# Setting scores, values, V projection and the probabilities' turn alternately, in halves, on TensorE

## The edit

On TensorE the scores, the values, the V projection and the turn of the probabilities are each cut into two halves, and the halves are set alternately; the two mask matmuls that open the scores become a step of their own. The MLP's down-projection is split into two matmuls before the values and one behind them. In slots of piece 2 the up-projection comes behind the scores instead of ahead of them, and VectorE subtracts the maxima ahead of the gate product there. ScalarE copies V's second half later, and the swap of V's weights between layers moves with it.

```diff
--- before.py
+++ after.py
@@ -938,13 +938,14 @@
                 for c in range(2):
                     product(pb[:, c, :], j, IN + c * 512).then_inc(proj_k, 1)
 
-            def project_v(n, j, ahead):
+            def project_v(n, j, c, ahead):
                 G = n * NB + j
-                for c in range(2):
-                    if ahead:
-                        pe.wait_ge(rot_q, BASE + 2 * G + 3 + c)
-                        pe.wait_ge(sq_q, BASE + 2 * G + 3 + c)
-                    product(pa[:, c, :], j, 2 * IN + c * 512).then_inc(proj_v, 1)
+                if ahead:
+                    pe.wait_ge(rot_q, BASE + 2 * G + 3 + c)
+                    pe.wait_ge(sq_q, BASE + 2 * G + 3 + c)
+                else:
+                    pe.wait_ge(v_kept, BASE + 2 * G)
+                product(pa[:, c, :], j, 2 * IN + c * 512).then_inc(proj_v, 1)
 
             def turn_qk(n, j, part):
                 G = n * NB + j
@@ -961,20 +962,23 @@
                         mm = pe.transpose(ptr[:, half, c * P:(c + 1) * P], qkr[:, part, s:s + P], ident[:, :])
                     mm.then_inc(qk_turned, 1)
 
-            def scores(n, j):
+            def mask(n, j):
                 G = n * NB + j
                 pe.wait_ge(resid, BASE + G - 1)
                 pe.wait_ge(less, BASE + 2 * G)
-                pe.wait_ge(qk_kept, BASE + 4 * G + 4)
-                if j % 2 == 0 and j > 0:
-                    pe.wait_ge(k_halo, BASE + NB // 2 * n + j // 2)
                 for s in range(2):
                     pe.matmul(psc[:, s, :], identb[:, :], maskt[:, 1 if j == 0 else 0, :], start=True, stop=False,
                               skip_group_check=True)
+
+            def scores(n, j, a):
+
+                G = n * NB + j
+                pe.wait_ge(qk_kept, BASE + 4 * G + 3 + a)
+                if j % 2 == 0 and j > 0:
+                    pe.wait_ge(k_halo, BASE + NB // 2 * n + j // 2)
                 k0 = (j % 2) * P
-                for p in range(CH):
-                    a, pp = p // 4, p % 4
-                    at = (2 * pp + a) * WIN
+                for pp in range(4):
+                    p, at = 4 * a + pp, (2 * pp + a) * WIN
                     for r in range(QUAD):
                         skip = W if j == 0 and r == 0 else 0
                         for s in range(2):
@@ -982,27 +986,30 @@
                                            qT[64 * s:64 * s + 64, p, W * r:W * r + W],
                                            kT[64 * s:64 * s + 64, p, k0 + W * r + skip:k0 + W * r + WIN],
                                            start=False, stop=True, skip_group_check=True)
-                mm.then_inc(scored, 1)
-
-            def turn_p(n, j, turned):
+                if a == 1:
+                    mm.then_inc(scored, 1)
+
+            def turn_p(n, j, s, turned):
+
                 C = n * NB + j
                 pe.wait_ge(p_normed, BASE + C + 1)
                 if turned:
-                    pe.wait_ge(qk_kept, BASE + 4 * C + 8)
+                    pe.wait_ge(qk_kept, BASE + 4 * C + 7 + s)
                 else:
                     pe.wait_ge(o_kept, BASE + 2 * C)
-                for s in range(2):
-                    for i in range(4):
-                        mm = pe.transpose(ptr[:, s, i * P:(i + 1) * P],
-                                          pr[:, s, 2 * i:2 * i + 2, :].rearrange("p a k -> p (a k)"), ident[:, :])
-                    mm.then_inc(p_turned, 1)
-
-            def values(n, j):
+                for i in range(4):
+                    mm = pe.transpose(ptr[:, s, i * P:(i + 1) * P],
+                                      pr[:, s, 2 * i:2 * i + 2, :].rearrange("p a k -> p (a k)"), ident[:, :])
+                mm.then_inc(p_turned, 1)
+
+            def values(n, j, half):
+
                 C = n * NB + j
-                pe.wait_ge(p_kept, BASE + 2 * C + 2)
-                pe.wait_ge(v_placed, BASE + 16 * VROWS * (C + 1))
-                pe.sem_inc(pe_gate, 1)
-                for r in range(QUAD):
+                if half == 0:
+                    pe.wait_ge(p_kept, BASE + 2 * C + 2)
+                    pe.wait_ge(v_placed, BASE + 16 * VROWS * (C + 1))
+                    pe.sem_inc(pe_gate, 1)
+                for r in (2 * half, 2 * half + 1):
                     for pp in range(4):
                         for s in range(2):
                             for a in range(2):
@@ -1049,11 +1056,12 @@
                     pe.matmul(pb[:, 1 - s, :], w1_s[:, s * FC + c, :], xg[:, :], start=True, stop=True)\
                         .then_inc(f_gate if s else f_a, 1)
 
-            def mlp_down(M, t):
-                for c in range(FC):
-                    pe.wait_ge(f_u, BASE + FC * M + FC)
+            def mlp_down(M, t, lo, hi):
+                pe.wait_ge(f_u, BASE + FC * M + FC)
+                for c in range(lo, hi):
                     mm = pe.matmul(pb[:, 0, :], w2_s[:, c, :], u[:, c, :], start=(c == 0), stop=(c == FC - 1))
-                mm.then_inc(f_out, 1)
+                if hi == FC:
+                    mm.then_inc(f_out, 1)
 
             def mlp(k, M, t, part):
                 if k == 0:
@@ -1065,8 +1073,8 @@
                         mlp_up(M, t, 0)
                 elif k == 2:
                     mlp_up(M, t, 1 + part)
-                elif part == 1:
-                    mlp_down(M, t)
+                else:
+                    mlp_down(M, t, *((0, 2) if part == 0 else (2, FC)))
 
             def slot(n, j, ahead=True, body=True, behind=True, feed=True, fed=True, swap=None, fresh=None):
 
@@ -1093,15 +1101,18 @@
                     project_k(na, ja)
                 if body:
                     turn_qk(n, j, 1)
-                    if not ahead:
-                        pe.wait_ge(v_kept, BASE + 2 * G)
+                    mask(n, j)
+                if behind:
+                    turn_p(nc_, jc, 0, body)
+                if body:
+                    scores(n, j, 0)
+                if behind:
+                    turn_p(nc_, jc, 1, body)
+                if body:
                     if j == 0 and fresh is not None:
                         pe.wait_ge(w_v, BASE + fresh + 1)
-                    project_v(n, j, ahead)
-                if behind:
-                    turn_p(nc_, jc, body)
-                if body and k != 2:
-                    scores(n, j)
+                    project_v(n, j, 0, ahead)
+                    scores(n, j, 1)
                 if feed:
                     if ahead:
                         pe.wait_ge(rot_k, BASE + 2 * G + 4)
@@ -1109,10 +1120,12 @@
                     else:
                         pb_clear(pe, before[0], before[1])
                     mlp(k, M, t, 0)
-                if body and k == 2:
-                    scores(n, j)
                 if behind:
-                    values(nc_, jc)
+                    values(nc_, jc, 0)
+                if body:
+                    project_v(n, j, 1, ahead)
+                if behind:
+                    values(nc_, jc, 1)
                 if feed:
                     if j == 6 and fresh is not None:
                         pe.wait_ge(w_mlp, BASE + fresh + 1)
@@ -1192,14 +1205,13 @@
                     act.activation(pT[:, s, :, :].rearrange("p i n -> p (i n)"), ptr[:, s, :],
                                    ACT.Copy).then_inc(p_kept, 1)
 
-            def keep_v(n, j):
+            def keep_v(n, j, c):
                 G = n * NB + j
-                for c in range(2):
-                    act.wait_ge(proj_v, BASE + 2 * G + c + 1)
-                    if c == 0:
-                        act.wait_ge(v_placed, BASE + 16 * VROWS * G)
-                        act.wait_ge(pvd, BASE + 2 * G - 2)
-                    act.activation(v_s[:, j % 2, c * 512:(c + 1) * 512], pa[:, c, :], ACT.Copy).then_inc(v_kept, 1)
+                act.wait_ge(proj_v, BASE + 2 * G + c + 1)
+                if c == 0:
+                    act.wait_ge(v_placed, BASE + 16 * VROWS * G)
+                    act.wait_ge(pvd, BASE + 2 * G - 2)
+                act.activation(v_s[:, j % 2, c * 512:(c + 1) * 512], pa[:, c, :], ACT.Copy).then_inc(v_kept, 1)
 
             def exps(n, j):
                 G = n * NB + j
@@ -1288,16 +1300,13 @@
                 if behind:
                     keep_p(nc_, jc)
                 if body:
-                    keep_v(n, j)
+                    keep_v(n, j, 0)
                 if swap is not None and j == 6:
                     act.wait_ge(w_in, BASE + 16 * LOADS * (swap + 1))
                     act.wait_ge(proj_k, BASE + 2 * G + 4)
                     take_qk(swap)
                     act.wait_ge(rot_k, BASE + 2 * G + 4)
                     take_rot(swap)
-                if swap is not None and j == 7:
-                    act.wait_ge(proj_v, BASE + 2 * G + 2)
-                    take_v(swap)
                 if body and j == 0:
                     take_x(n, b, 1)
                 if body and j == 4 and following is not None:
```

(15 more changed lines are left out.)

## What the kernel has to compute

```python
def attn_layer(x, Wqkv, qs, ksc, Wo):
    q, k, v = (sh(t) for t in jnp.split(x @ Wqkv, 3, -1))
    q = l2norm(q) * qs
    k = l2norm(k) * ksc
    q = q * cos * scale + rotate_half(q) * sin * scale
    k = k * cos * inv + rotate_half(k) * sin * inv
    out = local_attention(q, k, v)      # windows of 32, keys of this window and the one before
    return out.transpose(0, 2, 1, 3).reshape(b, n, INNER) @ Wo

def ffn_layer(x, g, bln, W1, b1, W2, b2):
    xn = (x - mu) / jnp.sqrt(var + 1e-05) * g + bln
    a, gate = jnp.split(xn @ W1 + b1, 2, -1)
    return a * jax.nn.gelu(gate, approximate=False) @ W2 + b2

for i in range(DEPTH):                  # 6
    x = attn_layer(shift_tokens(x), ...) + x
    x = ffn_layer(shift_tokens(x), ...) + x
```

## Baseline

| | |
|---|---|
| median of 3 runs | 4406.88 us (4396.54 to 4409.22) |
| profiled execution: its time, its span | 4398.14 us, 4396.4 us |
| TensorE matmuls busy in the span | 3789.7 us (86%) |
| TensorE weight loads | 2771.2 us (63%) |
| VectorE | 3178.1 us (72%) |
| ScalarE | 2597.1 us (59%) |
| GpSimd | 2216.7 us (50%) |
| granted TensorE clock, mean | 0.935 of full speed |

### One profiled run, no edit

How to read it: one execution, slowest core, us unless ns; L and a number is a source line. 1 busy time by engine, 2 the same in 40 slices (tenths; PEclk the granted TensorE clock), 3 DMA queues, 4 the chain that set the end, 5 groups by cost and what they waited for, 6 DMA issues and landing times. The chain is left out here.

```text
span 4396.4 us, 153781 instructions
## 1 busy us (share of the span) xinstructions
PE 3789.7 (86%) x66385; PEld 2771.2 (63%) x66640; DVE 3178.1 (72%) x6075; ACT 2597.1 (59%) x4625; POOL 2216.7 (50%) x1128
## 2 busy tenths in 40 slices
PE   3488888558999899998999989999899999899997
PEld 2133333257777777776777767777677777677774
DVE  7466666557777778777777778777777778777774
ACT  2045444445666666666666566666666666666664
POOL 0100000066666666666666666566666667666652
PEclk7599999879999999998999999999999999999998
DMA  2322221023112132121222112312213121111212
GB/s 82 51 37 31 38 39 14 22 63 83 49 51 52 46 83 56 50 53 45 72 63 52 50 45 54 82 50 53 53 48 84 51 55 50 48 50 48 53 50 68
DMA packets 161063, 233.61 MB, mean 53 GB/s; under 512 B 43158, under 2 KB 69396, under 8 KB 158612
## 3 DMA queue, kind: packets, MB, share of 16 engines
q1 hardware_dynamic: 160404, 223.89, 21.1%
HBM read 49.31 MB, written 10.49 MB: 14 GB/s over the span
## 5 line engine op out<-in xcount | busy, mean ns | idle before, releaser
L1562 POOL TENSOR_TENSOR byc<-byc,bys 128x1024 f32<-128x1024 f32 x384 | 915.1, 2386 | 545.7 <-DVE byc L1377 545.5
L1569 POOL TENSOR_TENSOR qkr<-byc,rn 128x1024 f32<-128x1024 f32 x384 | 722.6, 1903 | 421.8 <-DVE rn L648 421.8
L1015 PE MATMUL ptr<-pT,v_win 64*64 64x32 f32 x18432 | 443.8, 222 | 130.3 <-issue 129.9
L1015 PEld LDWEIGHTS ptr<-pT,v_win 64*64 64x64 f32 x18432 | 404.6, 136 | 220.1 <-issue 211.0
L566 DVE TENSOR_REDUCE mx<-p_max 128x1 f32<-128x512 f32 (+3 forms) x768 | 393.7, 553 | 206.5 <-PE p_max L416 161.5
L1585 POOL TENSOR_TENSOR xs_lo<-h_t,xs_hi 64x512 fp32r<-64x512 f32 x96 | 112.7, 1174 | 787.4 <-ACT xs_hi L1248 783.6
L553 ACT ACTIVATE p_t<-p_exp 128x1024 f32<-128x1024 f32 (+1 forms) x320 | 291.7, 938 | 353.7 <-PE p_exp L442 189.9
L1170 ACT ACTIVATE qT<-ptr 128x512 f32<-128x512 f32 x384 | 209.0, 596 | 491.0 <-PE ptr L961 481.0
L1578 POOL TENSOR_TENSOR pr<-pr,rsum 128x1024 f32<-128x1024 f32 x192 | 365.7, 1905 | 234.0 <-DVE rsum L1423 234.0
L1026 PEld LDWEIGHTS psc<-oT,wo_s 128*128 128x128 f32 x3072 | 415.5, 213 | 106.7 <-issue 102.6
L1384 DVE TENSOR_REDUCE ss<-sq 128x16 f32<-128x1024 f32 x384 | 448.2, 1208 | 0.0
(11 more groups left out here) (160 smaller groups left out, 8433.8 us busy)
## 6 DMA issues: line engine op xcount, KB each, us to landing
v_win<-v_s SPq DMA_DIRECT2D x768, 128.0 KB, 2.4
v_win<-v_s SPq DMA_DIRECT2D x768, 64.0 KB, 2.0
q_stack<-qk_parts SPq DMA_DIRECT2D x144, 64.0 KB
k_stack<-qk_parts SPq DMA_DIRECT2D x144, 64.0 KB
wqkv_in<-in_L_ffn_Wqkv SPq DMA_DIRECT2D x6, 1536.0 KB
qk_parts<-parts SPq DMA_DIRECT2D x16, 384.0 KB, 2.9
rot_next<-c_rotary SPq DMA_DIRECT2D x6, 1024.0 KB
fs<-h_t SPq DMA_DIRECT2D x48, 128.0 KB, 2.3
```

Of the source, the lines that this page charges most:

```text
L1015: mm = pe.matmul(ptr[64 * s:64 * s + 64, a, pp * P + W * r:pp * P + W * r + W], v, pT[at:at + 64, s, pp, W * r:W * r + W], start=True, sto ...
L1562: pool.tensor_tensor(byc[:, j % 2, part, :], byc[:, j % 2, part, :], bys[:, part, :], ALU.add).then_inc(added, 1)
L1569: pool.tensor_tensor(qkr[:, part, :].rearrange("p (h s d) -> p h s d", s=2, d=HALF), byc[:, j % 2, part, :].rearrange("p (s h d) -> p h s ...
```

## Forecast, written ahead of the run

TensorE was taken to set the pace, its largest single loss being late instructions. Terms of -145, -15, +25 and +30 us summed to about -105 us, giving 4295 us, 8 in 10 between 4200 and 4400.

## On the chip

Faster: a run takes 2.9% less time than it did.

| | before | after |
|---|---|---|
| median, us | 4404.69 (4 runs, 4396.54 to 4409.22) | 4276.52 (4 runs, 4271.4 to 4279.11) |
| ratio, 95% interval | | 0.971 (0.9692 to 0.9727) |
| span of the profiled run, us | 4396.4 | 4277.3 |
| granted clock, mean | 0.935 | 0.957 |

A forecast was written before the change was run, and what follows sets the result against it.

The forecast's parts named there:

- issue: TensorE's idle time in values' and scores' matmuls, 197 us, read as instructions arriving late; about three quarters removed, -145 us.
- the alternation that breaks the burst: Burst of 512 cut into four of 128, with half a V projection, half a probabilities' turn and MLP work between.
- Changes between small and full tiles: On TensorE, more changes between small and full tiles, guessed at 0.15 us a block: +30 us.
- The probabilities' turn waits 0.5 us for the copy of k: TensorE waits about 0.5 us where VectorE is held by the deviation step, two blocks in eight: +25 us.
- The wait ahead of the MLP's up-projection: More work before the up-projection hides part of its 32.4 us wait: -15 us.
- the stall merely moves to the new bursts: Stall moves and TensorE waits 0.5 us for k's copy in every block, ending near 4470 us; slower given 0.14.

## Review

### Why the prediction came out on the right side, and which of its steps missed

The main cause of the gain: TensorE no longer runs out of instructions in the middle of its densest burst, the 128 tiny matmuls of the scores and 128 of the values, each with its weight load. Before, it stood idle for 197.3 us in these matmuls with nothing to wait for but instructions; after, for 15.5 us. Of the 185 idle gaps over 0.25 us there, 184 stood at the same place of the instructions counted in 256s, as long as one instruction packet. Adding five matmuls of 128x512 between scores and values in a quarter of the blocks, and nothing else, cut the stall there from 1.42 to 0.45 us a block and made the kernel 0.9% faster (interval 0.5% to 1.2%) although it did more. The Trainium skill tells of the mechanism in "Runtime: NRT & Kernel Launch" (Instruction fetch mechanics): each engine's instructions are streamed in blocks of 16 KiB, 256 instructions. The packets of this trace agree, 16,384 bytes each. The Trainium skill holds there that the cost of a block's boundary is mostly hidden. In this kernel it was not, at 197.3 us, so here the measurement decides.

Step by step:

- *The idle time called "issue" is late instructions, and breaking the burst removes about 145 us of it.* Right in cause; the term measured 181.8 us. The stretch that had to be won was short: in half of the blocks before, a matmul of the MLP already stood between scores and values; its 1.06 us took about 0.9 us off the stall (0.44 and 0.47 us there, 1.35 and 1.42 us where nothing stood between). I had not split the stall by these blocks.
- *It is the alternation that breaks the burst, with MLP work as an addition.* Wrong in its weight. With the up-projection moved behind the scores and the down-projection split, and nothing alternated, the kernel took 4260.21 us, 0.9628 of the time before (0.9596 to 0.966). With the alternation alone it took 4306.43 us, 0.974 (0.9712 to 0.9768). Both together, the change, gave 0.971 (0.9692 to 0.9727): less than the MLP part alone. Once one part had spread the burst, the other had little stall left to remove, and the halves still cost their price.
- *The clock.* Left out of the sum, and the largest miss. TensorE's time at the lower of its two clock levels fell from 245.7 to 44.4 us over 176 blocks, which is worth an estimated 93.7 us. It goes with the stalls: over the kernel before, the one with five added matmuls, the MLP part alone, the halves alone, the change with half of V set first, and the change, issue time in scores and values (1000 to 4200 us) was 188.4, 148.2, 83.3, 39.2, 33.1 and 15.5 us, and time at the lower level 245.7, 194.5, 109.2, 47.8, 61.4 and 44.4 us. Where the five added matmuls shortened the stall to 0.45 us, the blocks spent no time at the lower level (1.55 us a block before). That the shorter stall did this, and not the added work, is not shown: blocks before with stalls as short spent 1.3 to 1.5 us at it.
- *Changes between small and full tiles cost 0.15 us a block, 30 us.* A guess, and too small by a factor of three. The work at full clock rose by 78.4 us over 176 blocks, 0.45 us a block. By my tally of stretches without idle time, a block's scores went from 1.41 to 1.57 us, and V's projection from 1.48 us whole to 0.88 and 0.90 us in halves. It is the halves that cost this: with them alone the work at full clock took 2864.4 us, with the MLP part alone 2791.5 us, before 2783.6 us. That it is the change of tile shape in them is the likely reason, which no run tried by itself.
- *The probabilities' turn waits 0.5 us for the copy of k in two blocks of eight, 25 us.* The wait was named rightly and was 103.0 us, about 1 us in every second block. I took the blocks in which VectorE takes the MLP's deviation, two in eight (its piece 1), for the only ones; they waited 44.7 us, nearly twice my size. VectorE is late in the two with the down-projection (piece 3) too, and they waited 56.1 us. VectorE's timeline and ScalarE's after show it around the end of a block with the up-projections (piece 2):

```profile
2640.55 0.75 DVE L1477 SCALAR_TENSOR_TENSOR gl<-pb,vec,gl 128x512 f32<-128x512 f32 x1 [3.49 <-ACT gl L1245]
...
2642.94 1.22 DVE L1435 TENSOR_REDUCE psumr<-pr 128x16 f32<-128x1024 f32 x1 [0.67 <-ACT pr L1221]
2644.19 0.25 DVE L1439 RECIPROCAL rsum<-psumr 128x16 f32<-128x16 f32 x1
2644.36 0.63 DVE L1393 TENSOR_TENSOR bys<-pa,rot 128x512 f32<-128x512 f32 x1
```

```profile
2639.74 0.70 ACT L1245 ACTIVATE gl<-pb,vec 128x512 f32<-128x512 f32 x1
...
2646.82 0.60 ACT L1171 ACTIVATE sq<-pa 128x512 f32<-128x512 f32 x1 [0.54 <-DVE byc L1393]
2647.31 1.08 ACT L1186 ACTIVATE kT<-ptr 128x512 f32<-128x512 f32 x2
```

  VectorE waits 3.49 us for the last gelu, which stands behind ScalarE's copies of the values' output and of V. It then has sums and residual to do, starts q's products of the next block at 2644.36, and so holds ScalarE's square and behind it the copy of k, at 2647.31. Setting half of V ahead of the turn cut that wait to 26.3 us, and the kernel to 0.9616 of the time before; a part of the wait came back at other places, as TensorE's idle time fell by 27 us where the wait had fallen by 77 us.
- *The wait ahead of the MLP's up-projection falls by 15 us.* Half of that came: it fell from 32.4 to 24.5 us.
- *On the other side, the stall merely moves to the new bursts and the copy of k is waited for in every block, near 4470 us.* The stall did not move (15.5 us). The figure does not follow from its terms: 0.5 us in each of 192 blocks is 96 us, which on 4407 us gives about 4500 us.

The sum of -105 us thus came near the measured -128 us by luck, by errors that met: the clock (-93.7 us) and 37 us more of issue on one side, 78 us more of k-copy wait and some 48 us more for the halves' work on the other. The figures of the clock and of the halves' work are for 176 of the 192 blocks, so the terms do not add up to the whole.

What stays open: what sets the distance of at least 3.2 us between instruction packets. No run tried the MLP part with only some of the alternation.

### What to carry to other kernels

When a busy engine shows "issue" idle time inside a run of tiny instructions, count instructions per microsecond around it: here two runs of 256 instructions on end, 1.4 and about 2 us long, ran dry, as packets of 256 came no less than 3.2 us apart. About 1 us of few-instruction work set inside the run took about 0.9 us off the stall; five matmuls whose product nobody reads even paid for themselves, together with the clock. Move work that is there anyway before cutting runs into halves, since the halves cost 0.45 us a block here and shortened the distance to what other engines must copy first. Price a stall with the clock it takes along: here the clock was worth nearly as much as the idle time.

### What the runs showed of the hardware

- Instruction packets of TensorE start no less than 3.2 us apart (the least interval is 3.2 to 3.3 us in all six traces), and after a stall in scores or values TensorE goes on about 2.5 us after the start of one. These stalls stand at one place within 256 instructions: 184 of 185 in the kernel before, 19 of 19 in the changed one, 172 of 173 with the five added matmuls. In the kernel before, the densest 128 weight loads with their 128 matmuls were issued in 1.2 us.
- Ten instructions and about 1.1 us of added matmuls in 48 of the blocks took 41 us off the median (4424.31 to 4383.34 us).
- Just ahead of the first six falls to half clock behind 1000 us in the kernel before, TensorE's longest idle times were 0.61, 2.64, 1.87, 0.34, 1.78 and 1.61 us.
